# A fused attention and mixture-of-experts kernel: the second attention's biases move into TensorE products, and the high and low halves to two engines

## What was changed

The biases of queries, keys and values are added by TensorE: a second, bfloat16 matmul in the same bank multiplies the picking matrix with a tile that holds the bias in three bfloat16 parts. ScalarE copies the high halves from the bank into both of their places in the stack, VectorE subtracts them from the bank for the low ones and copies the values; GpSimd's copies and the tile `qk2` are gone. The gate's bias is added by a matmul in the same way, and VectorE reads the logits from the bank. The parts of all three biases are made by GpSimd. The first attention's weights are issued by two queues, and the first steps wait for the identity alone. `ORDER` is new as a whole; it has 477 `w_fill` steps.

```
+STACK = 2 * NH * 32
...
+        qkv_parts = sb("qkv_parts", [P, 3 * D], BF16)
+        gate_parts = sb("gate_parts", [P, T * E], BF16)
...
-        qk2 = sb("qk2", [P, 2 * HQ * HD])
-        stack2 = sb("stack2", [P, 2 * HQ, 32], F16)
+        stack2 = sb("stack2", [P, T * STACK + 32], F16)
...
+        def highs(t):
+
+            heads = stack2[:, t * STACK:t * STACK + STACK + 2 * HD].rearrange("p (a x) -> p a x", a=2)[:, :, 0:STACK // 2]
+            return heads.rearrange("p a (h m e) -> p a h m e", m=4, e=HD)[:, :, :, 0:2]
+
+        def lows(t):
+
+            heads = stack2[:, t * STACK + 2 * HD:t * STACK + STACK - 2 * HD].rearrange("p (a m e) -> p a m e", a=2, e=HD)
+            return heads[:, :, 0::4]
+
...
-            for j, (dst, src) in enumerate(QKV1):
+            sp.dma_start(ident[:, 0:P], c_square[:, 0:P]).then_inc(ident_in, 16)
+            load_x(0)
+            for dst, src in QKV1[0:3]:
                 sp.dma_start(dst, src).then_inc(qkv1_in, 16)
-                if j == 0:
-                    load_x(0)
...
-            pe.wait_ge(qkv1_in, 16 * len(QKV1))
+            pe.wait_ge(ident_in, 16)
...
+                if n == 0:
+                    pe.wait_ge(qkv1_in, 16 * len(QKV1))
...
+                if n == 0 and t == 0:
+                    pe.wait_ge(parts_p["qkv"].sem, parts_p["qkv"].upto(0, "low"))
                 nc.tensor.matmul(bank(f"d_qkv{t}", n)[:, 0:3 * D], hnT[:, t * P:(t + 1) * P], w_qkv2[:],
-                                 start=True, stop=True).then_inc(d_t.sem, 1)
+                                 start=True, stop=False)
+                nc.tensor.matmul(bank(f"d_qkv{t}", n)[:, 0:3 * D], pick_parts[:], qkv_parts[:],
+                                 start=False, stop=True).then_inc(d_t.sem, 1)
...
-                pe.wait_ge(d_p.sem, d_p.upto(n, "stack"))
+                pe.wait_ge(d_v.sem, d_v.upto(n, "lo1"))
...
+                if n == 0:
+                    pe.wait_ge(parts_p["gate"].sem, parts_p["gate"].upto(0, "low"))
+                nc.tensor.matmul(out2[:, 0:T * E], pick_parts[:], gate_parts[:], start=True, stop=False)
                 for t in range(T):
                     mm = nc.tensor.matmul(out2[:, t * E:(t + 1) * E], h2T[:, t * P:(t + 1) * P], w_gate[:],
-                                          start=True, stop=True)
+                                          start=False, stop=t == T - 1)
...
+            for dst, src in QKV1[3:]:
+                act.dma_start(dst, src).then_inc(qkv1_in, 16)
...
+            def d_hi(n, t):
+                act.wait_ge(d_t.sem, d_t.upto(n, f"qkv{t}"))
+                if t == 0:
+                    wait(act, d_u, n - 1, "kT")
+                nc.scalar.copy(highs(t), bank(f"d_qkv{t}", n)[:, 0:2 * D].rearrange(
+                    "p (a h z e) -> p a h z e", a=2, h=NH, z=1).broadcast_to([P, 2, NH, 2, HD])
+                               ).then_inc(d_h.sem, 1)
...
-            def d_b(n, t):
-                dve.wait_ge(d_t.sem, d_t.upto(n, f"qkv{t}"))
+            def d_lo(n, t):
+                dve.wait_ge(d_h.sem, d_h.upto(n, f"hi{t}"))
+                heads = bank(f"d_qkv{t}", n)[:, 0:2 * D].rearrange("p (a h e) -> p a h e", a=2, h=NH)
+                nc.vector.tensor_tensor(lows(t), heads, highs(t)[:, :, :, 0], ALU.subtract).then_inc(d_v.sem, 1)
                 if t == 0:
                     wait(dve, f_t, n - 2, "pv3")
-                    wait(dve, d_v, n - 1, "lo")
-                nc.vector.tensor_tensor(
-                    qk2[:].rearrange("p (a t x) -> p a t x", a=2, t=T)[:, :, t, :],
-                    bank(f"d_qkv{t}", n)[:, 0:2 * D].rearrange("p (a x) -> p a x", a=2),
-                    b_qkv2[:, 0:2 * D].rearrange("p (a x) -> p a x", a=2), ALU.add)
-                nc.vector.tensor_tensor(
-                    halves(v2[:, n % 2, t]), bank(f"d_qkv{t}", n)[:, 2 * D:3 * D].rearrange("p (c v e) -> p c v e", c=8, v=2),
-                    b_qkv2[:, 2 * D:3 * D].rearrange("p (c v e) -> p c v e", c=8, v=2), ALU.add).then_inc(d_v.sem, 1)
-
-            def d_hi(n):
-                dve.wait_ge(d_v.sem, d_v.upto(n, "qkv1"))
-                wait(dve, d_u, n - 1, "kT")
-                q3 = qk2[:].rearrange("p (h e) -> p h e", e=HD)
-                nc.vector.tensor_copy(stack2[:, :, 0:HD], q3).then_inc(d_v.sem, 1)
-
-            def d_lo(n):
-                dve.wait_ge(d_v.sem, d_v.upto(n, "hi"))
-                q3 = qk2[:].rearrange("p (h e) -> p h e", e=HD)
-                nc.vector.tensor_tensor(stack2[:, 0:HQ, 2 * HD:3 * HD], q3[:, 0:HQ], stack2[:, 0:HQ, 0:HD],
-                                        ALU.subtract)
-                nc.vector.tensor_tensor(stack2[:, HQ:, HD:2 * HD], q3[:, HQ:], stack2[:, HQ:, 0:HD],
-                                        ALU.subtract).then_inc(d_v.sem, 1)
+                nc.vector.tensor_copy(halves(v2[:, n % 2, t]),
+                                      bank(f"d_qkv{t}", n)[:, 2 * D:3 * D].rearrange("p (c v e) -> p c v e", c=8, v=2)
+                                      ).then_inc(d_v.sem, 1)
...
-                nc.vector.tensor_tensor(lg[:], out2[:, 0:T * E].rearrange("p (t e) -> p t e", t=T), b_gate[:],
-                                        ALU.add).then_inc(f_v.sem, 1)
-                dve.wait_ge(f_v.sem, f_v.upto(n, "lg"))
-                nc.vector.tensor_reduce(top[:], lg[:], X, ALU.max).then_inc(f_v.sem, 1)
+                lg = out2[:, 0:T * E].rearrange("p (t e) -> p t e", t=T)
...
-            def p_parts(n):
-                dve.wait_ge(experts_in, 16 * len(EXPERTS))
...
+            def in_parts(parts, whole, done):
+
+                nc.gpsimd.tensor_copy(parts, whole).then_inc(done.sem, 1)
+                pool.wait_ge(done.sem, done.upto(0, "top"))
+                nc.gpsimd.tensor_tensor(whole, whole, parts, ALU.subtract).then_inc(done.sem, 1)
+                pool.wait_ge(done.sem, done.upto(0, "rest"))
+                for j in (1, 2):
+                    nc.gpsimd.tensor_copy(parts[32 * j:32 * j + 32, :], whole[32 * j:32 * j + 32, :]).then_inc(done.sem, 1)
+                pool.wait_ge(done.sem, done.upto(0, "middle2"))
+                nc.gpsimd.tensor_tensor(whole[64:96, :], whole[64:96, :], parts[64:96, :], ALU.subtract
+                                        ).then_inc(done.sem, 1)
+                pool.wait_ge(done.sem, done.upto(0, "less"))
+                nc.gpsimd.tensor_copy(parts[64:96, :], whole[64:96, :]).then_inc(done.sem, 1)
+                pool.wait_ge(done.sem, done.upto(0, "low"))
+
+            def q_parts(n):
+                nc.gpsimd.memset(pick_parts[:], 0.0).then_inc(pick_p.sem, 1)
+                pool.wait_ge(pick_p.sem, pick_p.upto(0, "clear"))
+                for j in range(3):
+                    nc.gpsimd.memset(pick_parts[32 * j:32 * j + 1, :], 1.0).then_inc(pick_p.sem, 1)
+                pool.wait_ge(pick_p.sem, pick_p.upto(0, "pick2"))
+                pool.wait_ge(weights_in, WEIGHTS_IN)
+                in_parts(qkv_parts[:], b_qkv2[:], parts_p["qkv"])
+                in_parts(gate_parts[:], b_gate[:].rearrange("p t e -> p (t e)"), parts_p["gate"])
+
+            def p_parts(n):
+                pool.wait_ge(experts_in, 16 * len(EXPERTS))
+                in_parts(b_parts[:], b_down[:], parts_p["down"])
...
-            def d_stack(n):
-                pool.wait_ge(d_v.sem, d_v.upto(n, "lo"))
-                move(stack2[:, 0:HQ, HD:2 * HD], stack2[:, 0:HQ, 0:HD])
-                move(stack2[:, HQ:, 2 * HD:3 * HD], stack2[:, HQ:, 0:HD]).then_inc(d_p.sem, 1)
```

More of the change, by code:

```diff
@@ L122 @@
 ROOTS = 2
[L123 removed]
+ONLY = dict(a_root=tuple(range(ROOTS)), a_pow=tuple(range(ROOTS, B)), p_bT=(0,), p_bTc=(0,), q_parts=(0,), p_parts=(0,), p_plan=tuple(last for last, *_ in PLANS), **{f"q_pad{e}": (PADDED,) for e in range(E)})
 ORDER = {
[L125 to L126 removed]
[46 rows of a table removed]
[L173 to L183, removed]
[L184 to L452 removed]
@@ new lines @@
+    "a_load": (0, 2, 1, 3, 204, 349, 347, 572, 703, 862, 1033, 1135, 1280, 1500, 1616, 1778),
+    "q_parts": (4,),
+    "w_fill": (5, 6, 7, 8, 9, 10, 13, 14, 15, 16, 17, 18, 20, 21, 22, 23, 24, 25, 32, 33, 34, 35, 36, 37, 41, 42, 43,
[23 rows of a table added]
+    "a_xT": (11, 26, 52, 120, 269, 394, 512, 627, 772, 924, 1063, 1193, 1402, 1594, 1659, 1819),
+    "a_xTc": (12, 31, 55, 182, 282, 408, 545, 637, 799, 941, 1067, 1204, 1422, 1605, 1674, 1827),
+    "a_qkv": (19, 38, 118, 199, 314, 454, 596, 740, 879, 1011, 1175, 1327, 1493, 1657, 1813, 1913),
@@ new lines @@
+    "a_rope": (27, 40, 135, 206, 318, 462, 605, 741, 884, 1015, 1178, 1333, 1505, 1658, 1820, 1923),
+    "a_sum": (28, 48, 139, 223, 324, 473, 630, 756, 898, 1021, 1194, 1345, 1521, 1669, 1832, 1929),
+    "a_root": (29, 54),
+    "a_split": (30, 56, 166, 301, 352, 530, 645, 792, 946, 1126, 1221, 1432, 1537, 1703, 1870, 1992),
+    "a_stack": (39, 84, 169, 316, 375, 546, 671, 811, 962, 1134, 1245, 1441, 1564, 1709, 1884, 2011),
```

(166 more changed lines are left out.)

260 lines of the change are left out of this document (removed), and 138 rows, old and new, of the table ORDER.

## The program it belongs to

```
def reference(x, ...):                                  # x: 16 x 256 x 128, float32
    x = layernorm(x + attention1(x))                    # 16 heads of 8, 4 key heads, rope, tanh cap, causal
    h = layernorm(x) * ln1_g + ln1_b                    # from here: the block FFN
    q, k, v = h @ wq + bq, h @ wk + bk, h @ wv + bv     # 16 heads of 8
    o = softmax(q k^T / sqrt(8)) v                      # not causal
    x2 = x + o @ wo + bo
    h2 = layernorm(x2) * ln2_g + ln2_b
    idx = argmax(h2 @ gate_w + gate_b)                  # one of 8 experts for each token
    y = relu(h2 @ w1[idx] + b1[idx]) @ w2[idx] + b2[idx]
    return layernorm(x2 + y)
```

## Where the time went without the edit

| | |
|---|---|
| median of 3 runs | 633.97 us |
| profiled execution | 635.63 us, span 633.9 us |
| TensorE matmuls (PE) | busy 567.6 us, 90% of the span |
| weight loads (PEld) | 352.8 us, 56% |
| VectorE (DVE) | 490.2 us, 77% |
| ScalarE (ACT) | 422.2 us, 67% |
| GpSimd (POOL) | 416.9 us, 66% |
| chain that ended last, by engine | PE 56%, DVE 17%, issue 6%, POOL 6%, SP queue 4%, ACT 4%, DMA 4% |
| chain that ended last, by line, the first four | PE L1033 8%, PE L857 (fillers) 7%, DVE L1386 6%, PE L1019 5% |

### Its profile

How to read it: one execution, slowest core, us unless ns; L and a number is a source line. 1 busy time by engine, 2 the same in 40 slices (tenths; PEclk the granted TensorE clock), 3 DMA queues, 4 the chain that set the end, 5 groups by cost and what they waited for, 6 DMA issues and landing times.

```text
span 633.9 us, 17034 instructions
## 1 busy us (share of the span) xinstructions
PE 567.6 (90%) x6112; PEld 352.8 (56%) x6112; DVE 490.2 (77%) x1360; ACT 422.2 (67%) x645; POOL 416.9 (66%) x441
## 2 busy tenths in 40 slices
PE   3797789999998999999999999999999999888892
PEld 2364344555554655565555665556556566578792
DVE  1735995888987898989799989999998878555452
ACT  1384716777797488696879588969777573645560
POOL 3357947377768686778795878969766162635564
PEclk9588897999998899999999999999999999999997
DMA  5600001000010000000102230000113309255650
GB/s 118 184 2 18 1 26 46 10 2 10 2 44 19 10 9 20 20 10 10 37 10 70 76 101 24 11 1 8 54 43 95 102 23 332 77 153 147 185 147 12
DMA packets 31731, 35.98 MB, mean 57 GB/s; under 512 B 6890, under 2 KB 23696, under 8 KB 31648
## 3 DMA queue, kind: packets, MB, share of 16 engines
q1 hardware_dynamic: 27712, 27.16, 15.4%
q0 software_dynamic: 2784, 6.43, 2.8%
...
## 4 chain that ended last, share of the span: by engine, by line
PE 56%; DVE 17%; issue 6%; POOL 6%; SPq 4%; ACT 4%; DMA 4%; ACTq 0%; POOLq 0%; DVEq 0%
PE out L1033 8%; PE ring_p L857 7%; DVE mx L1386 6%; PE ring_s L1019 5%; PE ring_p L1099 4%; PE ring_s L999 4%; PE out L918 3%; PE ring_s L905 3%; PE ring_p L1087 2%; PE ring_p L970 2%; SPq L788 2%; PE ring_p L977 2%; PE out L942 2%; PE out L931 2%; DMA qs<-mT 2%
## 5 line engine op out<-in xcount | busy, mean ns | idle before, releaser
L1386 DVE TENSOR_REDUCE mx<-ring_s 128x4 f32<-128x1024 f32 x128 | 152.1, 1218 | 8.5 <-PE ring_s L999 6.7
L1160 ACT ACTIVATE p<-ring_s 128x1024 f32<-128x1024 f32 x128 | 125.0, 1030 | 26.2 <-PE ring_s L1019 25.7
L857 PE MATMUL ring_p<-blank 128*128 128x256 f16 x633 | 111.6, 286 | 14.8 <-DMA w_qkv<-in_L_attn_w_v 9.5
L1129 ACT ACTIVATE p<-ring_s 128x1024 f32<-128x1024 f32 x96 | 96.7, 1023 | 33.6 <-PE ring_s L905 31.9
L1590 POOL TENSOR_SCALAR stack<-stack 128x256 f16<-128x256 f16 (+1 forms) x96 | 65.5, 705 | 65.8 <-DVE stack L1378 33.6
L1587 POOL TENSOR_TENSOR rs<-ms,small 128x40 f32<-128x40 f32 x14 | 96.1, 6861 | 14.8 <-DVE ms L1249 14.4
L1606 POOL TENSOR_SCALAR_AFFINE_SELECT p<-p 128x512 f32<-128x512 f32 (+1 forms) x96 | 76.4, 805 | 36.8 <-ACT p L1133 36.1
L1133 ACT ACTIVATE p<-p 128x1024 f32<-128x1024 f32 x96 | 99.0, 1059 | 0.5
L857 PEld LDWEIGHTS ring_p<-blank 128*128 128x128 f16 x633 | 58.1, 102 | 50.2 <-issue 24.5
L1033 PE MATMUL out<-p,v 128*32 128x256 f32 x1024 | 68.3, 394 | 0.0
L999 PE MATMUL ring_s<-kc,qs 32*128 32x256 f16 x512 | 50.3, 278 | 8.1 <-DVE qs L1300 3.4
...
(10 more groups left out here) (169 smaller groups left out, 1084.4 us busy)
## 6 DMA issues: line engine op xcount, KB each, us to landing
...
qs<-mT SPq DMA_DIRECT2D x64, 2.0 KB
...
out<-t_y,t_idx POOLq DMA_INDIRECT x39, 2.7
...
```

The lines of the kernel that those rows point to most:

```text
L857: nc.tensor.matmul(spare[:, 0:256], blank[:, 0:P], blank[:, 0:256], start=True, stop=True)
L1129: nc.scalar.activation(p1[:, u], bank(f"b_sc{u}", n)[:], ACT.Tanh, scale=float(ISQ / CAP)).then_inc(b_s.sem, 1)
L1160: nc.scalar.activation(p2[:, u], bank(f"e_sc{u}", n)[:], ACT.Exp, scale=float(ISQ)).then_inc(e_s.sem, 1)
L1386: nc.vector.tensor_reduce(mx2[:, t, 2 * pair:2 * pair + 2, 2 * k:2 * k + 2], bank(f"d_mx{j}", n)[:].rearrange("p (z g s) -> p z g s", z=2, ...
```

## A guess before measuring

VectorE was taken as the bound, with ScalarE third. From 634 us, 13 less for VectorE's work, 2 less for the start and 2 more for bias parts gave about 621; with removed fillers 618 us, range 603 to 633.

## Timing with the edit

The edit cost 6.1% of the run time.

The changed kernel takes 673.19 us (median of ten runs, 670.64 to 677.34), the kernel before 634.67 us on the same occasions: a ratio of 1.061, with a 95% interval of 1.058 to 1.065.

A forecast was written before the change was run, and what follows sets the result against it.

The forecast's parts named there:

- half of the 24 us of work that VectorE loses: VectorE, over 16 batches: about 1.5 us less work each, 24 us; about half, 13 us, expected to reach the end.
- the earlier start: Start of the kernel: TensorE's first instruction waited until 9.52 us for weights, now issued from two queues; worth about 2 us.
- the making of the bias parts: GpSimd, once: some 20 us of passes, an estimate, which may hold early masks back by some 2 us.
- the removed fillers: TensorE: the new order has 477 fillers for 731, which may return some more time, from about 621 to 618 us.
- ScalarE's extra 1.2 us per batch: ScalarE gains two copies of about 583 ns per batch; it can take that, at about 82% busy, though waits may return.
- The way to the other side: Fewer fillers leave TensorE gaps, its clock drops and ScalarE's copies delay exponentials: near 645 us; slower by over 1% had 0.08.

## Afterwards

### Why the prediction was wrong

The forecast was 618 us: 634, less half of the 24 us of work that VectorE loses, less 2 us for the earlier start, plus 2 us for the making of the bias parts, which gives 621, and some 3 us less for the removed fillers. The kernel takes 673 us.

**The main cause is the new order of the steps, in which the first attention's power on GpSimd ends late.** For each batch VectorE sums mean squares, GpSimd takes their inverse root by a power, and VectorE scales queries and keys by it. The power takes 6.79 us in 14 of the 16 batches. In the kernel before it ended in time: VectorE waited 1.5 us in all for it, and 6.8 us of powers stood in the chain that ended last. In the new order VectorE waits 35.0 us, in 10 of 14 batches, and the power is 9.5% of the chain, about 63 us, more than any other line. With the power replaced by a subtraction of 0.27 us the changed kernel took 613.9 us, 59.3 less; the kernel before took 629.5, 5.0 less; the new operations in the old order 658.0, 5.6 less. So the exposure comes with the new order. Put together: without the power the change is worth 629.5 - 613.9 = 15.6 us, and the exposure costs 59.3 - 5.0 = 54.3. That their difference, 38.7, is the measured loss (673.2 - 634.7 = 38.5) only splits the loss and is no check. A second sign is the chain, where the power grew by 56 us, and where it has 57.8 us with the old operations in the new order; but the chain is no price list, as with the new operations in the old order it has 27.1 us of the power, and the subtraction gave back 5.6.

**The step that failed** is "of the 24 us I expect about half to reach the end". It took a sum of busy times, halved it, and gave the new table of ranks no term of its own, as if every other step would stay as well hidden as before; the runs put the power's exposure in its place, 54.3 us. The diff held the new table, and the risk could have been read from it: between the mean squares and the scaling VectorE does 0.4, 2.4, 3.3 and 0.7 us of other work in batches 2, 6, 10 and 12 of the changed kernel, by its trace, where it did 3.9, 6.1, 6.4 and 7.6 before; the power between them takes 6.79. Over the 14 batches it is 92.4 us against 118.5. The reading gives the risk and not the price: the old order too had less than 6.79 us in six batches, and VectorE waited for the power in two of them alone, as in the others it was waiting for something else.

**The sizes of the operations were about right.** ScalarE's copy was put at 583 ns and took 590; VectorE's subtraction at 440 and took 419; VectorE's work was to fall by 24 us and fell by 29.1. The bias parts on GpSimd were put at 20 us and took about 14, by the sum of their groups. With the power out of both kernels the change gives 15.6 us, close to the 16 that were forecast; that agreement holds only for a kernel with a quick root, and may be luck, as the half that was to reach the end was not worked out.

**Operations and order cannot be judged apart.** The new operations in the old order took 663.6 us, and 658.0 with a quick root, so for another reason: there VectorE waits 35.4 us for ScalarE's high halves, against 10.6 in the changed kernel. The old operations in the new order took 708.3 us. The prediction counted ScalarE's extra 1.2 us per batch as affordable because of its busy share; what that wait points to is when ScalarE comes to the copy in its own queue.

**The way to the other side was half seen.** The prediction named falling clocks after fewer fillers, with 645 us. The clock did fall, from 0.955 to 0.917 in the profiled executions and to 0.886 to 0.897 in other runs, but fewer fillers are not what cost the time: with 254 more, 731 again, the clock was 0.913 to 0.918 in three runs of four, and the kernel took 680.8 us. The clock falls behind the stalls: in the changed kernel TensorE was full and granted 1.00 in the 10 us from 220 us on, was busy for 6.63 of the next 10, and was granted 0.68 in the 10 after those, where it was full again. The Trainium skill's page "TensorE: Matmul & The Clock Gate" (Part 1: The HAM clock gate) says that the clock follows how busy the engine has lately been, and the trace agrees, by those windows. With the power replaced by a subtraction the profiled clock was 0.949, with as few fillers as in the changed kernel. What part of the 54 us is clock was not measured apart.

**The start** came earlier by 2.2 us at the scaling of the first batch (16.9 against 19.1 us), near the 2 us that were forecast; whether they reached the end was not measured.

**What stays open** is how to give the power its room in this order, and by which steps behind the scaling its lateness reaches the end. Three attempts gave nothing: the scaling later on VectorE (675.3 us; the wait moved to TensorE's transposes, 14.4 us for the stack), the whole first part of a batch earlier (728.1 us; then a short power of the layer norm and the masks stood behind the long one on GpSimd), and the roots on VectorE (670.7 us; VectorE had 27 us more work, and the stretch from mean squares to scaling, summed over 14 batches, was 149.7 us against 141.6). Only the subtraction shortened that stretch (101.3 us) and gave time back, and it changes the values. The length alone does not set the time either: it is 133.5 us in the kernel before. A version with the right values and the time of 614 us was not found.
